# Three PSUM banks for scores and three for transposed scores, worked through one 512-column bank at a time

**Profiler page.** How to read it: one execution, slowest core, us unless ns; L and a number is a source line. 1 busy time by engine, 2 the same in 40 slices (tenths; PEclk the granted TensorE clock), 3 DMA queues, 4 the chain that set the end, 5 groups by cost and what they waited for, 6 DMA issues and landing times.

```text
span 1215.6 us, 24499 instructions
## 1 busy us (share of the span) xinstructions
PE 996.8 (82%) x6746; PEld 462.0 (38%) x6747; DVE 865.5 (71%) x1582; ACT 794.5 (65%) x1296; POOL 696.8 (57%) x1029
## 2 busy tenths in 40 slices
PE   3378898887989988898898989889777888989980
PEld 1212222232322323232232332323124777888970
DVE  6386787887879888897888879788942453445545
ACT  2137787776778777877777778777674554545540
POOL 5131434657385755747566385754435777877753
PEclk9659999999999999999999999999998998989995
DMA  8420413234231423334143231424021233345668
GB/s 240 61 51 15 68 26 63 44 69 87 55 70 44 79 43 67 60 56 77 35 69 54 61 70 41 79 35 71 14 67 52 74 91 91 96 139 170 166 205 211
DMA packets 141222, 96.27 MB, mean 79 GB/s; under 512 B 21861, under 2 KB 134610, under 8 KB 141138
## 3 DMA queue, kind: packets, MB, share of 16 engines
q1 hardware_dynamic: 132434, 77.34, 30.5%
q0 software_dynamic: 8704, 17.97, 4.8%
HBM read 40.91 MB, written 28.60 MB: 57 GB/s over the span
## 4 chain that ended last, share of the span: by engine, by line
PE 38%; issue 15%; POOL 13%; ACT 9%; SPq 8%; DVE 8%; DMA 8%; DVEq 1%; POOLq 0%; ACTq 0%
PE ps L829 11%; ACT probs L1033 8%; PE ps L811 7%; PE ps L802 5%; DMA q_st<-shift_l 4%; PE ps L877 3%; PE ps L894 3%; DVE maxes L1262 3%; SPq L505 2%; POOL ys_d L1599 2%; POOL rest L1446 2%; PE ps L886 1%; PE ps L736 1%; PE ps L731 1%; DMA probs<-row_d 1%
## 5 line engine op out<-in xcount | busy, mean ns | idle before, releaser
L1262 DVE TENSOR_REDUCE maxes<-ps 128x2 f32<-128x1024 f32 x512 | 614.2, 1221 | 158.1 <-PE ps L802 150.6
L1033 ACT ACTIVATE probs<-ps 128x1024 f32<-128x1024 f32 x512 | 524.0, 1023 | 171.8 <-PE ps L811 169.9
L811 PE MATMUL ps<-q_st,k_st 64*128 64x512 bf16 x1024 | 199.9, 386 | 97.5 <-ACT probs L1033 77.9
L829 PE MATMUL ps<-probs,v_aug 128*32 128x512 f32 x2048 | 273.7, 606 | 0.8 <-ACT o_aug L1029 0.8
L802 PE MATMUL ps<-k_st,q_st 62*128 62x512 bf16 x1024 | 205.1, 398 | 25.2 <-DMA k_st<-k_parts 17.0
L1483 POOL TENSOR_TENSOR shift_h<-shift_n,one 16x128 bf16<-16x128 f32 x64 | 25.0, 390 | 257.9 <-ACT shift_n L1012 257.9
L1529 POOL DMA_INDIRECT xs_d<-h,rows_o x128 | 125.4, 979 | 36.4 <-issue 36.4
L802 PEld LDWEIGHTS ps<-k_st,q_st 62*128 62x128 bf16 x1024 | 49.4, 93 | 251.0 <-DVE maxes L1262 124.5
L1378 DVE COPY probs<-ps 88x256 f32<-88x256 f32 x144 | 60.4, 420 | 118.2 <-PE ps L886 111.9
L811 PEld LDWEIGHTS ps<-q_st,k_st 64*128 64x128 bf16 x1024 | 50.5, 93 | 196.5 <-ACT probs L1033 147.3
L894 PE MATMUL ps<-wd_t,probs 88*128 x576 | 94.4, 288 | 0.1
(11 more groups left out here) (216 smaller groups left out, 1337.9 us busy)
## 6 DMA issues: line engine op xcount, KB each, us to landing
q_st<-q_parts SPq DMA_DIRECT2D x192, 64.0 KB
k_st<-k_parts SPq DMA_DIRECT2D x192, 64.0 KB
probs<-ys_d SPq DMA_DIRECT2D x24, 256.0 KB, 5.1
q_st<-xs_d SPq DMA_DIRECT2D x72, 65.0 KB
k_st<-xs_d SPq DMA_DIRECT2D x72, 65.0 KB
x_r<-L_attn_x SPq DMA_DIRECT2D x16, 256.0 KB
x_d<-x_s SPq DMA_DIRECT2D x16, 256.0 KB, 2.4
probs<-x_d SPq DMA_DIRECT2D x16, 256.0 KB, 6.7
```

The lines of the kernel that those rows point to most:

```text
L811: mm = pe.matmul(ps[:, 2 * EXP_AREA + side, :], k_st[b % 2][rows, j, P * t:P * (t + 1)], q_st[b % 2][rows, j, :], start=True, stop=True)
L829: mm = pe.matmul(ps[VW * i:VW * (i + 1), PV_BANK, :], v_aug[bp % 2][:, hh, GROUP * gp + i, :], probs[:, gp % 2, i, S * hh:S * (hh + 1)], s ...
L1033: act.activation(probs[:, g % 2, pair_at:pair_at + 2, S * t:S * (t + 1)], ps[:, 2 * EXP_AREA:2 * EXP_AREA + 2, :], ACT.Exp, scale=SCALE).t ...
L1262: dve.tensor_reduce(maxes[g % 2][:, :, hh // 2, tile:tile + 1], ps[:, 2 * area:2 * area + 2, :], AX.X, ALU.max).then_inc(maxes_done, 1)
```

**Timings so far.**

| | before |
|---|---|
| median of 3 runs | 1219.65 us (1214.65 to 1221.04) |
| the profiled execution: time, span | 1217.43 us, 1215.6 us |
| TensorE matmul busy | 996.8 us (82%) |
| VectorE busy | 865.5 us (71%) |
| ScalarE busy | 794.5 us (65%) |
| GpSimd busy | 696.8 us (57%) |
| DMA packets, moved | 141222, 96.27 MB |

**Task.**

```python
mod = (silu(c) @ wmod).reshape(16, 6, 1, 128)          # sa, ca, ga, sb, cb, gb; |ga|, |gb| at least 0.25
h = layernorm(x) * (1 + ca) + sa
q, k, v = (h @ W.T + b for W, b in ((Wq, bq), (Wk, bk), (Wv, bv)))     # split into 16 heads of 8
x = x + ga * (softmax(q @ k.T / sqrt(8)) @ v @ Wo.T + bo)
h = layernorm(x) * (1 + cb) + sb
p, idx = top_k(h @ gate_w.T, 2); gating = onehot(idx) * softmax(p)
x = x + gb * sum_e gating[e] * ((silu(h @ wg[e].T) * (h @ wu[e].T)) @ wd[e].T)
```

**Change tried.** Per step, side 0 of the scores always uses bank 0 and side 1 alternates between banks 1 and 2; transposed scores likewise with bank 3 and banks 4 and 5. Each maximum and each exp is now two instructions of 512 columns, each with its own count on the semaphore; TensorE still raises one signal for both sides. TensorE's wait for a step is now for side 0 of the step before (and, with it, both sides of the one before that).

```diff
+def bank_of(first, side, step):
+    return first + 1 + step % 2 if side else first
...
-                            wait(pe, maxes_done, lambda b: STEPS * b + step + AHEAD_STEPS - 1, b, d)
+                            wait(pe, maxes_done, lambda b: 2 * (STEPS * b + step + AHEAD_STEPS) - 1, b, d)
...
-                                mm = pe.matmul(ps[:, 2 * half + side, :], q_st[bs % 2][rows, js, P * t:P * (t + 1)],
+                                mm = pe.matmul(ps[:, bank_of(SCORE_BANK, side, step), :], q_st[bs % 2][rows, js, P * t:P * (t + 1)],
...
-                            wait(pe, exps_done, lambda b: STEPS * b + step, b, d)
+                            wait(pe, exps_done, lambda b: 2 * (STEPS * b + step) - 1, b, d)
...
-                                mm = pe.matmul(ps[:, 2 * EXP_AREA + side, :], k_st[b % 2][rows, j, P * t:P * (t + 1)],
+                                mm = pe.matmul(ps[:, bank_of(EXP_BANK, side, step), :], k_st[b % 2][rows, j, P * t:P * (t + 1)],
...
-                            act.activation(probs[:, g % 2, pair_at:pair_at + 2, S * t:S * (t + 1)],
-                                           ps[:, 2 * EXP_AREA:2 * EXP_AREA + 2, :], ACT.Exp, scale=SCALE).then_inc(exps_done, 1)
+                            for side in range(2):
+                                act.activation(probs[:, g % 2, pair_at + side, S * t:S * (t + 1)],
+                                               ps[:, bank_of(EXP_BANK, side, step), :], ACT.Exp, scale=SCALE).then_inc(exps_done, 1)
...
-                            dve.tensor_reduce(maxes[g % 2][:, :, hh // 2, tile:tile + 1], ps[:, 2 * area:2 * area + 2, :],
-                                              AX.X, ALU.max).then_inc(maxes_done, 1)
+                            for side in range(2):
+                                dve.tensor_reduce(maxes[g % 2][:, side, hh // 2, tile:tile + 1],
+                                                  ps[:, bank_of(SCORE_BANK, side, step), :], AX.X, ALU.max).then_inc(maxes_done, 1)
```

The diff has three more parts. A partition now holds four neighbouring rows of a batch instead of rows 128 apart, so loads and stores of x, x1, the results and the output move 2 KB runs instead of 512 B:

```diff
-                sp.dma_start(x_r[:, :, :], x[b].rearrange("(t p) d -> p t d", p=P)).then_inc(xr_loaded, 16)
+                sp.dma_start(x_r[:, :, :].rearrange("p t d -> p (t d)"), rows_by_four(x[b])).then_inc(xr_loaded, 16)
...
+def rows_by_four(v):
+    return v.rearrange("(p t) d -> p (t d)", t=QT)
```

In the expert tiles TensorE reads the expert ids packed six to a number, once per pair of batches, and unpacks them by shift and mask, where it read four ids at a time before:

```diff
+                packs = nc.values_load_multi_w_load_instructions(
+                    tile_experts[:, at_pack], engines=[mybir.EngineType.PE], min_val=0, max_val=NE ** PACK - 1,
...
+                def unpack(m):
+                    experts[m] = nc.snap((packs[1 + m // PACK] >> (ID_BITS * (m % PACK))) & (NE - 1), engines=[mybir.EngineType.PE])
...
-                        if m % 4 == 2 and m + 2 < PAIR:
-                            read_experts(m + 2)
```

And the list LATE is spread over three pairs instead of two, with GpSimd's scatters put one by one between the expert tiles, its loop unrolled and a small multiply per tile left out:

```diff
-        + [(NB + 1, k) for k in range(6, 12)] + [None, (NB + 2, 2)])
-LATE_PAIRS = 2
+        + [(NB + 1, k) for k in range(6, 12)] + [None, None, (NB + 2, 2)])
+LATE_PAIRS = 3
...
-            scatter(NB - 3, None, range(2 * QT))
+            scatter(NB - 3, None, range(2))
...
-                        pool.tensor_tensor(gone[:, :], one[:, :], one[:, :], ALU.mult).then_inc(gone_step, 1)
```

More of the change, by code:

```diff
@@ L62 @@
 XT_BANK, GU_BANK, HT_BANK, Y_BANK = 0, 1, 3, 4
-EXP_AREA = 2
+SCORE_BANK, EXP_BANK = 0, 3
 STEPS = NH * QT // 2
@@ L83 @@
 PADDED = -(-PAIR // 4) * 4
+PACK, ID_BITS = 6, 3
+PACKS = PAIR // PACK
+assert PAIR % PACK == 0 and NE == 1 << ID_BITS
 ROW_C, ROW_S, ROW_KEEP, ROW_AT, ROW_BASE, ROW_G = (sum((D, D, 1, 1, NE)[:i]) for i in range(6))
 ROW_N = ROW_G + D
-MAP_TILE, MAP_TRI, MAP_THR, MAP_FILL, MAP_N = (sum((TILES, NE * NE, FULL, NSB * NE)[:i]) for i in range(5))
-MAP_STEPS = 14
+MAP_TILE, MAP_TRI, MAP_THR, MAP_FILL, MAP_PACK, MAP_N = (sum((TILES, NE * NE, FULL, NSB * NE, TILES)[:i]) for i in range(6))
+MAP_STEPS = 16
 ROOT_SEED = float(0x5F3759DF)
-LATE = ([(NB, k) for k in range(GROUP, NH)] + [(NB + 1, 2), None, None, None, (NB + 1, 3), None]
-        + [(NB + 1, k) for k in range(6, 12)] + [None, (NB + 2, 2)])
-LATE_PAIRS = 2
+LATE = ([(NB, k) for k in range(GROUP, NH)] + [(NB + 1, 2)] + [None] * 4 + [(NB + 1, 3), None]
+        + [(NB + 1, k) for k in range(6, 12)] + [None, None, (NB + 2, 2)])
+LATE_PAIRS = 3
+POOL_O, POOL_ROWS, POOL_NORM, POOL_PLACE = 0, 0, LATE.index((NB, 12)) - 1, (LATE.index((NB + 1, 2)) + 1, LATE.index((NB + 2, 2)) + 3)
 COUNT_AT = (NB - 1, 0)
@@ L258, in adaln_block @@
         rows_o = sb("rows_o", [P, 2 * QT], U32)
-        map_area = sb("map_area", [P, 2 * NPAIR * PADDED + NSB * NE + 4 * NE + NE * FULL + NE * NE + TILES * NE + 2 * TILES])
+        map_area = sb("map_area", [P, NPAIR * PADDED + PACKS * (NPAIR + 1) + 4 + LAG * PACKS + NSB * NE + 4 * NE + NE * FULL + NE * NE + TILES * NE + 2 * TILES])
         def parts(area):
@@ L290, in adaln_block @@
         tile_row = part(NPAIR * PADDED)[0:1].bitcast(I32).rearrange("p (q m) -> p q m", m=PADDED)
-        tile_expert = part(NPAIR * PADDED)[0:1].bitcast(I32).rearrange("p (q m) -> p q m", m=PADDED)
+        tile_experts = part(PACKS * (NPAIR + 1) + 4)[0:1].bitcast(I32)
+        packed = part(LAG * PACKS)[0:1]
         fill_row = part(NSB * NE)[0:1].bitcast(I32)
@@ L302, in adaln_block @@
         y_last = y_last + [stack((q_st[1], k_st[1])[i // 2])[:, 2 * S * (i % 2):2 * S * (i % 2 + 1)] for i in range(SBB - len(y_last))]
-        gone = sb("gone", [P, 1])
         rows_met = sb("rows_met", [P, 1])
@@ L362, in adaln_block @@
         filled = sem("filled")
-        gone_step = sem("gone_step")
         x_loaded = [sem(f"x_loaded{i}") for i in range(SLOTS)]
@@ L427, in load_x @@
                 n = NT // 4
-                sp.dma_start(x_all[:, n * q:n * (q + 1), :],
-                             x.rearrange("b (t p) d -> p (b t) d", p=P)[:, n * q:n * (q + 1), :]
+                b = NB // 4
+                sp.dma_start(x_all[:, n * q:n * (q + 1), :].rearrange("p (b t) d -> p b (t d)", t=QT),
+                             x.rearrange("b (p t) d -> p b (t d)", t=QT)[:, b * q:b * (q + 1), :]
                              ).then_inc(x_all_loaded[q], 16)
@@ L471, in load_x_a @@
                 b = batch_of(n, d)
-                sp.dma_start(x_a[:, :, :], x[b].rearrange("(t p) d -> p t d", p=P)).then_inc(xa_loaded, 16)
+                sp.dma_start(x_a[:, :, :].rearrange("p t d -> p (t d)"), rows_by_four(x[b])).then_inc(xa_loaded, 16)
                 if n > 1:
@@ L511, in store_x1 @@
                 b = batch_of(n, d)
-                sp.dma_start(x1_d[b].rearrange("(t p) d -> p t d", p=P), x1_s[:, :, :]).then_inc(x1_stored, 16)
+                sp.dma_start(rows_by_four(x1_d[b]), x1_s[:, :, :].rearrange("p t d -> p (t d)")).then_inc(x1_stored, 16)
             def load_row(n, d):
@@ L591, in results @@
             def results(n, d, v):
[L593 to L597, removed]
+                return rows_by_four(ys_d[bass.ds(n * S + v * NB * S if d is None else d * (2 * S) + (n * S + v * NB * S), S), :])
             def load_sums(j, q, d):
@@ L604, in load_sums @@
                 for v in range(2):
-                    sp.dma_start(by_tile(y_sum[j][:, S * v:S * (v + 1)]), results(n, d, v)).then_inc(sums_loaded[j], 16)
-                sp.dma_start(by_tile(x1_l[j]), x1_d[b].rearrange("(t p) d -> p t d", p=P)).then_inc(sums_loaded[j], 16)
+                    sp.dma_start(y_sum[j][:, S * v:S * (v + 1)], results(n, d, v)).then_inc(sums_loaded[j], 16)
+                sp.dma_start(x1_l[j], rows_by_four(x1_d[b])).then_inc(sums_loaded[j], 16)
                 sp.dma_start(gate_l[j], row_d[bass.ds(b, 1), ROW_G:ROW_N].to_broadcast([P, D])).then_inc(sums_loaded[j], 16)
@@ L612, in store_out @@
                 b = n if d is None else d * 2 + n
-                sp.dma_start(out[b].rearrange("(t p) d -> p t d", p=P), by_tile(y_sum[j][:, 0:S])).then_inc(out_stored[j], 16)
+                sp.dma_start(rows_by_four(out[b]), y_sum[j][:, 0:S]).then_inc(out_stored[j], 16)
             def pair(q, d=None):
@@ L664, in _ @@
             for i in range(SBB):
-                sp.dma_start(by_tile(x1_last[i]), x1_d[NB - SBB + i].rearrange("(t p) d -> p t d", p=P)
+                sp.dma_start(x1_last[i], rows_by_four(x1_d[NB - SBB + i])
                              ).then_inc(last_loaded[i], 16)
@@ L671, in _ @@
                 for v in range(2):
-                    sp.dma_start(by_tile(y_last[i][:, S * v:S * (v + 1)]), results(NB - SBB + i, None, v)
+                    sp.dma_start(y_last[i][:, S * v:S * (v + 1)], results(NB - SBB + i, None, v)
                                  ).then_inc(last_loaded[i], 16)
@@ L675, in _ @@
                 sp.wait_ge(last_step[i], 3)
-                sp.dma_start(out[NB - SBB + i].rearrange("(t p) d -> p t d", p=P), by_tile(y_last[i][:, 0:S])
+                sp.dma_start(rows_by_four(out[NB - SBB + i]), y_last[i][:, 0:S]
                              ).then_inc(last_stored, 16)
@@ L738, in misc_step @@
                 elif kind == "shift":
```

(62 more changed lines are left out.)

**Predicted.** The prediction took the exps' loop through one area in the attention as the bound, with no engine full. Banks at 36 us plus 8 us for the rest gave 1176 us, 8 times in 10 between 1145 and 1212 us.

**After the run.** New time over old: 0.9738, so faster.

The kernel after the change takes 1186.39 us (median of 9 runs, 1179.40 to 1187.59) against 1217.45 us beside it (10 runs): ratio 0.9738, 95% interval 0.9714 to 0.9762, about 31 us less. The profiled execution took 1181.81 us, its span is 1179.6 us.

What follows compares the result with a forecast made beforehand.

Steps and rivals of the forecast that it cites:

- 36 us for the banks: Attention: the step falls 0.07 us to 1.57 us, which over 512 steps gives 36 us.
- 8 us for the rest: Head, tail and expert tiles: bigger DMA runs, fewer expert-id reads and spread scatters together save 8 us, a guess.
- VectorE becomes the bound; with a few stalls left 1.57 us a step: Attention after the change: VectorE needs about 1.54 us a step, ScalarE 1.43 us; stalls make it 1.57 us.
- the loop through the exps' one area sets the pace: Attention before: TensorE rewrites the area only after an exp starting 0.43 us later and lasting 1.02 us; 1.64 us a step.
- a second instruction costs 0.15 us on each engine: Attention: two half exps take 1.17 us, 0.15 us above one of 1024 columns; the same assumed for maxima.
- VectorE's busy time is then the bound: Attention after the change: VectorE's maxima at 1.37 us plus 0.17 us of other work, about 1.54 us a step, bound it.
- the way to the slower side: Attention: second scores wait for the previous step's first maximum; step 1.70 us, kernel about 1250 us; chance of slower 0.10.
- A few stalls left: Attention after the change: stalls lift the step from VectorE's about 1.54 us to 1.57 us.

**Why the prediction was right, and in which steps it was wrong.**

The time was forecast at 1176 us, between 1145 and 1212; it is 1186.4. The direction held and so did the range, but the sum was put together from the wrong pieces: 36 us for the banks was far too much, 8 us for the rest too little, and it was luck that the two errors partly cancelled and left the time 10 us off.

**The main cause of the gain was not the bank change.** Of the 31 us, 16 come from the new list of late work and GpSimd's order in it: with that part alone the kernel took 1200.96 us against 1216.91. Before, eight scatters of 0.96 us stood ahead of a division of 0.41 us on GpSimd, and TensorE stood still for 4.13 us waiting for it, with the expert tiles in line behind; later it stood still for another 4.49 us, waiting for a normalisation that GpSimd came to late. After each of these waits the granted clock was 0.50 for 3 to 5 us. Both waits are gone with the new order; the stage behind the attention fell from 295 to 282 us by this part alone. The forecast allowed 8 us for everything that isn't banks, and called it a guess that no row carries. That term was too small: everything but the banks measured 18 us. The trace of before had the rows for it, TensorE's two waits for GpSimd, and the forecast didn't look there.

**The bank change was sized at 36 us and brought 4 alone (1212.55 us) and about 13 on top of the rest (9 to 18).** The step that failed is "VectorE becomes the bound; with a few stalls left 1.57 us a step". Measured are 1.615 us a step (1.639 before), with VectorE busy for 1.42 of them. TensorE, the fullest engine, was left out of that sum: its matmul records filled 531 us of the 600 between 240 and 840 us before, and 530 after.

- *That the loop through the exps' one area sets the pace, and the change opens it*: right, in the slots where it was the only limit. TensorE's matmuls waited 42.5 us for the exps between 240 and 840 us before, 5.8 us after, and a plain slot of two steps fell from 3.05 to 2.72 us, below the forecast 2 x 1.57 = 3.14.
- *That a second instruction costs 0.15 us on each engine*: too much. Two halves in a row overlap: 1.29 us for a pair of maxima against 1.23 for one of 1024 columns, 1.08 us for a pair of exps against 1.02. The Trainium skill, in Perfetto Trace Analysis, section Optimizing Scalar/DVE Operations, puts the data-access overhead of an instruction on PSUM at about 125 ns for VectorE and 51 ns for ScalarE. The trace agrees for ScalarE (0.06 us) and shows less for VectorE (0.06 us).
- *That VectorE's busy time is then the bound*: wrong. With maxima over half of the columns VectorE was idle for 237 us of the 600 us ahead of its maxima, and the step still took 1.57 us; the kernel took 1157.7 us. What bounds the plain slots is a chain: score, maximum of side 0, next score, through the one bank that side 0 has left. In these 600 us TensorE's matmuls show no idle time for the maxima before, and 30.3 us after; its weight loads waited 82 and 207 us. So its waits were moved more than removed: the matmuls' records leave 69 us of the 600 free before and 70 after, and fill 1.45 and 1.43 us a step (a wait that the tail of the record before it covers doesn't show). The forecast had this chain, but only as the way to the slower side; it came as a part of the likely case.
- *A few stalls left*: far too few. Six of the sixteen slots of a batch (two steps and one multiplication with the values each) became 0.32 to 0.40 us shorter; the others gained 0.1 us at most or gave back, slot 8 alone 0.94 us. There the rows that are subtracted from the scores stand in SyncE's queue behind twelve stack loads (the transfers that put the product terms of the next batch's k into place) of 0.65 us each and were waited for until 5.2 us after they went out. With half of those loads left out the kernel took 1149.5 us after the change and 1188.2 us before it, 37 and 26 us less: most of that wait is older than the change. How much is new stays open: about 10 us by these times, with an error of 6, but 2 us by the stages of the profiles; and of the 1.22 us that slot 8 won by it, 0.75 came back in slot 9 as a wait for the maxima. In slots 10 and 12 VectorE's side work stands between two maxima, which two full areas probably hid and one and a half don't: they went from 3.05 and 3.32 to 3.15 and 3.53 us, and with halved maxima to 2.66 and 3.29. And slot 6, at 3.06 us, gained nothing: TensorE's own work fills it.
- *The start*: not in the forecast. While only maxima run, the step rose from 1.15 to 1.40 us, and the banks cost 3 us there, alone as well as on top of the rest; the larger row runs are the likely source of the 4 us that the start gains without the banks (they weren't tried alone).

The Trainium skill says in the same section that where ScalarE and VectorE aren't saturated but cause bubbles on other engines, breaking up instructions may let work complete sooner. The trace agrees for the exps (42.5 to 5.8 us of waits on TensorE), which got a third bank as well; for the maxima, whose split went with the loss of half an area, TensorE's waits grew.

Left open: why the banks brought 4 us alone and 13 with the rest. By stage the two pairs of profiles agree (9.4 us less alone, 9.7 on top of the rest), the medians don't. The runs with the banks alone have the lowest granted clock on average of all (0.936 to 0.945, against 0.949 to 0.958 in the runs of before beside them), but that this is the cause wasn't tried.

**What to carry to other kernels.**

Opening one loop is worth no more than the distance to the next: before summing busy times, walk the slot along each chain that a shared buffer closes (score, maximum, score as well as score, exp, score), and count what each loses when banks move from one to the other. Then ask which slots wait for something with a latency of its own, a queue or a transfer, for a faster slot only meets it sooner. And in a diff of several parts, price each part by the wait that it touches; here a reordering on GpSimd, two rows of TensorE's idle time of 4 us each, brought at least as much as the part that gave the change its name. The fullest engine belongs into the sum too, here TensorE: a slot that it fills by itself gains nothing from banks.

**What the runs showed of the hardware.**

- Two PSUM reads of 512 columns in a row cost 0.06 us more than one of 1024, on VectorE as on ScalarE, although their records, 0.683 and 0.596 us on average, add up to 1.37 and 1.19 us.
- An indirect scatter holds GpSimd for 0.96 us, and 0.30 us more pass before the next one: eight in a row took 10 us (922.5 to 932.4).
- The granted TensorE clock, averaged over an execution, differs a little between kernels and runs, and within some kernels the time follows it: with the banks alone 1207.4 us at 0.945 to 1216.8 us at 0.936, after the change 1179.2 us at 0.952 to 1187.2 us at 0.946. With halved maxima it doesn't (1152.9 us at 0.948, 1159.4 us at 0.952). The runs of before beside the first of these had 0.949 to 0.958. In the kernel before, the windows from 900 to 950 and 950 to 1000 us, with TensorE's two waits of 4.13 and 4.49 us, were granted 0.93 and 0.97; with the new order alone, 1.00 in both. Busy time by window of the kernel before (the granted clock is the column before the last two):

```profile
900.00:950.00 50.00, 36.14 (x247) 22.36 (x243) 12.65 (x58) 27.20 (x56) 25.08 (x37) 0.93 0.32 83
950.00:1000.00 50.00, 41.57 (x309) 38.57 (x307) 25.11 (x87) 25.23 (x83) 38.91 (x58) 0.97 0.27 72
```

and of the kernel with the new order alone:

```profile
900.00:950.00 50.00, 42.40 (x318) 30.80 (x319) 17.23 (x67) 30.23 (x74) 34.12 (x46) 1.00 0.28 75
950.00:1000.00 50.00, 46.02 (x348) 42.78 (x346) 27.67 (x94) 28.52 (x94) 37.91 (x58) 1.00 0.31 82
```

In these stretches the clock fell where TensorE stood waiting. Right behind the two waits the kernel before has

```profile
936.00:938.00 2.00, 2.00 (x10) 1.90 (x10) 0.77 (x3) 0.58 (x3) 0.58 (x1) 0.50 0.10 33
963.00:965.00 2.00, 1.59 (x7) 1.62 (x8) 0.00 (x0) 0.47 (x1) 1.72 (x4) 0.50 0.00 0
```

A granted clock of 0.50 is the lower of TensorE's two levels, 1.2 GHz. It lasted until about 939 and 966 us; the four matmuls that had waited took 1.09 us each time, against 0.60 us with the new order. So here a wait cost more than its own length: these two are 8.6 us of idle time, and some 4 us more went at half the clock (an estimate: half of the 4.7 and 2.8 us that the lower level lasted).
